# Another order of the key tiles in attention: near-diagonal tiles spread among the far ones

## What was changed

The unit number now gives the key tile by a table for each query group instead of counting up. In all pairs of heads but the last the near tiles come at every second or third step with far ones between them; the first pass of a group is told by the unit number and no longer by tile 0. The lists that are made from the near or far units (the steps at which weight chunks are taken) follow the new order.

```diff
-def unit_of(i):
-    return i // 64, (i // 16) % 4, i % 16
...
+def key_order(qg):
+    near = [kt for kt in range(NT) if near_window(qg, kt)]
+    far = [kt for kt in range(NT) if not near_window(qg, kt)]
+    order, n = [], 0
+    for k in range(NT):
+        if n < len(near) and (k + 1) * len(near) > (n + 1) * NT - NT // 2:
+            order.append(near[n])
+            n += 1
+        else:
+            order.append(far.pop(0))
+    return order
+
+KEY_ORDER = [key_order(qg) for qg in range(4)]
+
+def unit_of(i):
+    hp, qg, k = i // 64, (i // 16) % 4, i % 16
+    return hp, qg, (KEY_ORDER[qg][k] if hp + 1 < HP else k)
...
-                            if kt == 0:
+                            if i % NT == 0:
                                 T.wait_ge(pj_copied, 64 * b + 8 * hp + 5 + qg)
...
-                                if kt == 0:
+                                if u % NT == 0:
                                     if u == 0:
                                         T.wait_ge(v_copied, 32 * (b + 1))
...
-                                                  start=(kt == 0),
-                                                  stop=(kt == NT - 1 and left == 512))
+                                                  start=(u % NT == 0),
+                                                  stop=(u % NT == NT - 1 and left == 512))
...
-                                                  start=(kt == 0), stop=(kt == NT - 1))
+                                                  start=(u % NT == 0),
+                                                  stop=(u % NT == NT - 1))
```

## The program it belongs to

```python
def attn(x):                         # 16 heads of 64
    scores = einsum('bnqd,bnkd->bnqk', q, k) + position_bias   # bias depends on k - q alone
    a = softmax(scores); return einsum('bnqk,bnkd->bnqd', a, v) ... @ Wo
def quant_weight(w):
    s = clip(mean(abs(w)), EPS); return clip(round(w / s), -1, 1) * s
def ffn(x, w1, w2):
    h = gelu(bitlinear(x, w1)); return bitlinear(h, w2)
x = x + attn(layernorm(x))
x = x + ffn(layernorm(x), w1, w2)
```

## Baseline

| | |
|---|---|
| time, median of 3 | 2516.36 us |
| the profiled execution's own time | 2519.33 us |
| its span (slowest core) | 2517.8 us |
| spans of the 8 cores | 2491.6 to 2517.8 us |
| TensorE matmul busy | 2277.6 us (90%) |
| ScalarE busy | 1475.7 us (59%) |
| VectorE busy | 1294.9 us (51%) |
| the exponentials (L802), 1024 in all | 1096.2 us, 1118 ns each |

### One profiled run, no edit

The page is one execution under the profiler, slowest core; times in us unless marked ns, Lnnn a source line. Parts: engine busy times, 40 slices in busy tenths (PEclk is TensorE's granted clock), DMA queues, the critical chain, the costliest instruction groups (busy, mean ns, idle before and its releaser), DMA issues.

```text
span 2517.8 us, 35558 instructions; the slowest of 8 cores (2491.6 to 2517.8 us)
## 1 busy us (share of the span) xinstructions
PE 2277.6 (90%) x10658; PEld 909.5 (36%) x10658; DVE 1294.9 (51%) x2552; ACT 1475.7 (59%) x1462; POOL 435.4 (17%) x599
## 2 busy tenths in 40 slices
PE   0599999888888789999999999999998979999997
PEld 0243333223232334444444333333332334444443
DVE  3365665767724688886335322322332576555531
ACT  1319999777796333343330599999999634333331
POOL 1001222212222211110010022222223211111000
PEclk9799999989998899999999999999999889999999
DMA  8705654566532665664482010011103474444332
GB/s 210 195 18 178 183 176 119 161 173 170 157 76 68 196 151 159 159 172 101 98 159 77 10 26 18 22 27 22 26 14 76 111 187 118 112 114 107 89 82 74
DMA packets 286902, 276.63 MB, mean 110 GB/s; under 512 B 212944, under 2 KB 233728, under 8 KB 286464
## 3 DMA queue, kind: packets, MB, share of 16 engines
q1 hardware_dynamic: 246176, 155.35, 25.4%
q0 software_dynamic: 39872, 117.61, 16.8%
q10 hardware_dynamic: 672, 1.40, 0.2%
HBM read 188.61 MB, written 51.89 MB: 96 GB/s over the span
## 4 chain that ended last, share of the span: by engine, by line
PE 72%; DMA 10%; DVE 6%; ACT 3%; issue 3%; DVEq 2%; SPq 1%; POOL 1%; ACTq 0%; POOLq 0%
PE PS L732 16%; PE PS L748 15%; PE PS L678 9%; PE PS L618 9%; PE PS L713 7%; PE PS L707 6%; PE PS L639 4%; PE PS L658 4%; ACT ew L802 3%; DMA w1q_dram<-w1o 2%; DVE w1o L996 2%; DMA den<-oTu 2%; DMA w2q_dram<-w1o 2%; DMA ln_dram<-hqT 1%; DMA recB<-rec_dram 1%
## 5 line engine op out<-in xcount | busy, mean ns | idle before, releaser
L802 ACT ACTIVATE ew<-PS,shiftc 128x1024 bf16<-128x1024 f32 x1024 | 1096.2, 1118 | 206.7 <-PE PS L678 205.2
L748 PE MATMUL PS<-w1q,xqT 128*128 128x512 fp8e4 x2048 | 453.1, 382 | 38.2 <-ACT h L812 38.2
L732 PE MATMUL PS<-w2q,hqT 128*128 128x512 fp8e4 x2048 | 446.6, 379 | 0.0
L678 PE MATMUL PS<-qT,kT 64*128 64x512 bf16 x2048 | 406.2, 392 | 30.5 <-ACT ew L802 28.2
L812 ACT ACTIVATE h<-PS,zeroc,sxc 128x512 bf16<-128x512 f32 x256 | 197.4, 777 | 377.7 <-PE PS L748 377.5
L713 PE MATMUL PS<-ew,vt 128*65 128x512 bf16 (+3 forms) x1280 | 361.4, 361 | 48.7 <-DVE ew L1061 32.2
L618 PE MATMUL PS<-ln1T,wqk 128*128 128x512 bf16 x1024 | 380.9, 392 | 3.1 <-DVE vd L932 3.1
L707 PE MATMUL PS<-ew,vd 128*65 128x512 bf16 (+3 forms) x1152 | 326.1, 347 | 0.3 <-DVE ew L1061 0.3
L748 PEld LDWEIGHTS PS<-w1q,xqT 128*128 128x128 bf16 x2048 | 201.3, 98 | 284.4 <-issue 47.0
L732 PEld LDWEIGHTS PS<-w2q,hqT 128*128 128x128 bf16 x2048 | 200.3, 98 | 241.7 <-issue 0.3
L822 ACT ACTIVATE hm<-h,magicc,hs 128x1024 f32<-128x1024 bf16 x128 | 148.6, 1231 | 215.2 <-DVEq L1110 215.2
(11 more groups left out here) (105 smaller groups left out, 1401.7 us busy)
## 6 DMA issues: line engine op xcount, KB each, us to landing
wch<-w1t_in SPq DMA_DIRECT2D x64, 512.0 KB, 4.6
wch<-w2t_in SPq DMA_DIRECT2D x64, 512.0 KB, 4.4
recB<-rec_dram POOLq DMA_DIRECT2D x64, 256.0 KB, 3.7
xo<-x_in POOLq DMA_DIRECT2D x32, 512.0 KB, 5.2
x_dram<-xo POOLq DMA_DIRECT2D x32, 512.0 KB, 3.2
xr<-x_dram POOLq DMA_DIRECT2D x64, 256.0 KB, 3.4
y_out<-xr POOLq DMA_DIRECT2D x64, 256.0 KB, 5.1
wqk<-wqk_in POOLq DMA_DIRECT2D x16, 512.0 KB, 5.8
```

Of the source, the lines that this page charges most:

```text
L678: T.matmul(bank[2 * (i % 2) + a], kT[hp % 2][64 * a:64 * (a + 1), 128 * kt:128 * (kt + 1)], qT[hp % 2][64 * a:64 * (a + 1), 512 * qg:512 * ...
L732: mm = T.matmul(bank[4 + e], hqT[n % 2][:, j, :], w2q[:, j, 512 * e:512 * (e + 1)], start=(j == 0), stop=(j == 31))
L748: mm = T.matmul(bank[hg % 4], xqT[:, dc, 128 * t:128 * (t + 1)], w1q[:, hg, dc, :], start=(dc == 0), stop=(dc == 7))
L802: S.activation(out=ew[i % NEW].rearrange("p a c -> p (a c)"), in_=PS[:, 1024 * (i % 2):1024 * (i % 2 + 1)], func=AF.Exp, bias=shiftc, scal ...
```

## On the chip

The edit saved 1.3% of the run time.

The time went from 2517.08 us (before, median of 4 runs) to 2484.74 us (after, median of 4): 0.9868 of before, 95% interval 0.9845 to 0.989, a gain of 1.3% or 32 us. The profiled execution took 2482.89 us, its span is 2481.3 us. Its slowest core is core 5; that of before was core 7. (In one of the four runs of each kernel the cores of one die show a lower clock and the time is longer; the ratios, and the times under Experiments, leave such runs out.)

A forecast was written before the change was run, and what follows sets the result against it. ScalarE's exponentials bound attention wherever VectorE keeps up; in the rounding stage VectorE's 211 us plus 24.6 us of store waits gave 235 us against 275, so 2516 - 40 = 2476 us, range 2459 to 2502 us.

The forecast's parts named there:

- ScalarE's exponentials bound attention except while the weights are rounded: Attention wherever VectorE keeps up: ScalarE busy 67.77 of 70 us and 96.58 of 100 us, 1.10 us a unit.
- near tiles in a row cost nothing elsewhere: Weight sums and second sequence: near tiles in a row already cost nothing, so no gain was expected there.
- A backlog behind packed chunks: Rounding of the weights: VectorE falls behind in packed far steps, the next near tile waits; at most 58 us can return.
- Store waits were to be partly covered: Rounding of the weights: spread chunks partly cover VectorE's store waits of 24.6 us (13.5 + 11.1).
- 40 us were forecast: Rounding of the weights: the stage falls from 275 us to near 235 us, 40 us less.
- I expect the stage to end near 235 us: Rounding stage, 197 units: VectorE's 211 us plus store waits of 24.6 us if none were covered gives 235 us.
- VectorE's work (1.07 us a unit with its gaps): Rounding stage: 1.00 us busy plus 0.07 us issue gaps a unit, a floor of 211 us.
- the 197 units of the forecast: Rounding stage: 197 exponentials that took 275 us, 211.9 busy and 63.0 idle; at 1.10 us each, 217 us.
- the 1.00: VectorE's busy time a unit in the rounding stage: 34.89 us for 35 units.
- The way to slower: Rounding stage: some 68 near tiles each behind a 1.36 us rounding and 0.42 us store wait lose 121 us, not 63.

## Afterwards

### Why the prediction was right, and by what

**The main cause.** The kernel became faster because the weight chunks, which go into far steps, are now spread over each query group instead of standing in runs of some 14 steps. The order of the key tiles itself does nothing. With the chunks spread and the key tiles left as before, the kernel took 0.9876 of the time before; the whole change took 0.9868; with the key tiles reordered and the chunks left packed it took 1.002. VectorE runs in program order, and behind a run of chunks its next short job for TensorE, a near multiplication of 0.4 us or the taking out of a group's results, came up to 5.1 us late. In the 208 units during which the weights are rounded, TensorE's waits for VectorE fell from 35.0 to 18.2 us, and the stretch from 286.6 to 254.3 us.

**Where the kernel is bound, and where nothing would come.** It was said that ScalarE's exponentials bound attention except while the weights are rounded, and that near tiles in a row cost nothing elsewhere. Right: while the weights are summed and in the second sequence ScalarE has the busy shares it had (67.77 of 70 us; 96.97 of 100 after 96.58), and nearly the whole gain of the kernel is that of the rounding stage, 286.6 to 254.3 us.

**How it was to come.** A backlog behind packed chunks, released by spreading them: right. The prediction put it as the near multiplications standing between the chunks; the run with the chunks spread and the key tiles in the old order (0.9876 of before) shows that it is enough to thin out the chunks. Store waits were to be partly covered: right, 24.6 us in the stretch that was read before (26.4 in the 208 units) became 14.1. How much they made of the backlog was left open: with a third store buffer alone, the chunks still packed, the kernel took 0.9917 of before and the 208 units 262.8 us, so removing them brings back most of the time without any spreading.

**The size.** 40 us were forecast, 32 came; 2484.74 us lies within 2459 to 2502, 8.7 above the 2476 named. The term that was off is "I expect the stage to end near 235 us": it added VectorE's work (1.07 us a unit with its gaps) and all its store waits, and allowed no other idle time. The 208 units took 254.3 us, which for the 197 units of the forecast is 241 (254.3 x 197 / 208). VectorE's busy time was less than assumed (199.1 us over 208 units, 0.96 each; the 1.00 came from one window of 50 us), and so were the store waits; but it also stood 14.5 us waiting for exponentials whose tiles it needed, which the sum gave no time. ScalarE was busy 223.6 of the 254.3 us, and VectorE 199.1 us, or 227 with its issue gaps and store waits; neither ran without standing for the other. That VectorE's work and its store waits belong in one sum was right: on the slowest core the third store buffer alone shortened the stretch of after by 0.3 us, dropping 45 us of VectorE's work alone by 8.5, both together by 18.4 (2.3, 6.6 and 14.8 us in the mean of the eight cores).

**What was not in the sum.** The prediction had no term for TensorE's clock. For the same 1119 recorded matmuls TensorE was busy 246.7 us before and 231.2 after, 15.6 us less, at a mean granted clock of 0.92 and 0.99; the other 16.8 us of the gain are its waits for VectorE. With the key tiles reordered and the chunks packed it had 24.6 us more waits (18.5 + 18.1 + 6.2, against 18.2) and 10.9 us more busy time (242.09 against 231.17) than after, and the stretch was 35.5 us longer. Busy and idle time add up to the stretch in any case, so these sums do not show that the clock caused half of the gain. That it took some time is seen at a stall of before: from 502 to 505 us TensorE worked without a pause at a granted clock of 0.50, and ScalarE, which waited for its scores, was busy for 1.12 of the 3 us. No run changed the clock alone, so how much it cost is not shown.

**The way to slower.** If each near tile had sat behind a rounding and a store wait with nothing absorbed, 2574 us would have come. It did not: the kernel that put near tiles among packed chunks, the nearest to it, took 1.002 of before. TensorE waited there 24 times for a near multiplication (15 + 9), with 71 near tiles in the 208 units, so most of them cost it no wait; what absorbed the delay, no run separates.

### What to carry to other kernels

Background work on an in-order engine should be spaced evenly between the short jobs that another engine waits for; putting it into the steps that look free packs it, and the next short job pays for the whole run. The Trainium skill, Perfetto Trace Analysis, section Optimization Strategy, says that where the most contended engine changes over time, interleaving those regimes may help; this case agrees, and shows that only the spacing of the background work counted (0.9876 of the time with it alone, 1.002 without). When such an engine is nearly full, add up its work and its waits for transfers: relieving one alone can let the other grow (in the mean of eight cores 2.3 and 6.6 us alone, 14.8 together).

### What was not expected of the hardware

Short stalls can cost more than their length. Windows of the kernel before, around the stall shown above:

```profile
488.00:493.00 5.00, 5.00 (x25) 1.55 (x24) 3.10 (x4) 5.00 (x6) 0.53 (x1) 1.00 0.73 220
494.00:498.00 4.00, 1.08 (x4) 0.29 (x4) 3.55 (x5) 1.86 (x2) 1.10 (x1) 1.00 0.89 274
498.00:502.00 4.00, 2.91 (x9) 0.88 (x10) 3.10 (x5) 1.12 (x1) 2.50 (x4) 0.58 0.47 115
502.00:505.00 3.00, 3.00 (x9) 0.59 (x8) 1.01 (x4) 1.12 (x1) 0.00 (x0) 0.50 0.86 113
505.00:509.00 4.00, 4.00 (x25) 1.83 (x24) 2.59 (x6) 3.45 (x4) 0.00 (x0) 0.94 0.65 203
```

TensorE was busy 1.08 of 4 us at 494 to 498; soon after it resumed its granted clock fell (0.58 at 498 to 502), and at 502 to 505 it works without a pause at a granted clock of 0.50 (1.2 instead of 2.4 GHz), and ScalarE, which waits for it, is busy 1.12 of 3 us. Its clock is back at about 505.5. In after, a wait of 1.26 us for the taking out of a group's results, at 486.7 us, left the clock at 1.00. The Trainium skill, TensorE: Matmul & The Clock Gate, section HAM oscillation, tells of a like pattern for waits on loads, where the next stretch of matmuls starts at the low clock; here the wait was for VectorE.

Some roundings that overlap GpSimd's multiplications are longer: 1.92 us at 498.64 before and 2.16 us at 626.35 in the run with packed chunks, each while such a pair runs. In these two traces and that of after, no rounding without such an overlap took over 1.32 us. Not every overlap lengthens the rounding: at 591.89 before it took 1.28 us inside such a pair, which itself took 3.56 us instead of the 2.57 us beside the rounding at 498.64. The Trainium skill, SBUF — State Buffer, section Who interferes with whom, says that a VectorE instruction with two inputs in SBUF contends with GpSimd's reads; the rounding has two, and the trace agrees (1.92 against 1.28 us).
